# Four transformer layers in one program: layer norm of seven batches moved into the tails of two attention stages, one weight load moved, two inverses split

## Chip, cores and metric

The kernel runs on one core of one Trainium2 chip. The metric is the device time of one execution in microseconds (us); the median of the runs is compared.

## The reference

The input has 8 sequences of 512 tokens with 128 features. Four layers follow, each of an attention and a feed-forward part, and after each part comes a layer norm without weights of the sum with its input:

```python
x = _layernorm(x + _L0_attn_ref(x, ...), axis=-1)   # windowed, softmax over 64 neighbours
x = _layernorm(x + _L0_ffn_ref(x, ...), axis=-1)    # 8 experts and a shared one
...                                                 # layers 1 and 2 likewise
x = _layernorm(x + _L3_attn_ref(x, ...), axis=-1)   # differential attention, 16 heads, rotary
x = _layernorm(x + _L3_ffn_ref(x, ...), axis=-1)    # local attention and gated layers

def _layernorm(x, axis=-1, eps=1e-05):
    m = jnp.mean(x, axis=axis, keepdims=True)
    v = jnp.var(x, axis=axis, keepdims=True)
    return (x - m) / jnp.sqrt(v + eps)
```

## The kernel before

The program is one list of eight stages, `a0 m0 a1 m1 a2 m2 a3 f3` (attention, experts, attention, ...; `f3` is the last feed-forward part). `X` and `Y` hold all eight batches on chip, 128 features by 512 tokens each; `PS` is the accumulator memory in eight banks of 512 columns. A stage reads `X` and writes its sum with the input to `Y[:, b, :]`. Behind each stage stands a block `layernorm` (L68 to L142), which turns `Y` into the next `X`. Stages and blocks are joined by block ends: the next block starts when all engines have finished the last one. Within a block each engine has its own list of instructions, written out by hand, and semaphores between them; an engine works its list in order.

**Layer norm.** For a batch: TensorE multiplies with a matrix of 1/128, which gives the mean in a bank (L95); VectorE subtracts it from `Y` (L118); ScalarE squares into `X` (L138); TensorE makes the variance (L99); ScalarE takes Ln (L132) and Exp with factor -0.5 (L134); VectorE multiplies (L114). The block does this for eight batches, three means ahead. SP, which issues the transfers, starts the next stage's weight loads at the block's start (L3089, L3091). After `m0` and `m2` batch 0 is already normalised within the expert stage by the class `Ahead`, so the block does seven.

**a0.** A loop over batches; the softmax and output part of batch b runs in the body of batch b + 1, and for the last batch in `tail`. There TensorE transposes the logits (`soften`), VectorE masks, takes the maximum and subtracts it (L2022 to L2027), ScalarE takes Exp (L1975) of four pieces, SP writes them skewed to memory (L1733) and reads them back as bands (L1744, two bands in place, so the third read waits for the first band's four turns). TensorE turns sixteen quads of bands (`turn_band`, L1849), VectorE copies each out of its bank (`keep_band`, L2046) and TensorE multiplies (`products`, L1864). `scale`, `turn_o`, `finish` end the batch. At the stage's beginning SP writes zeros to the memory of the bands eight times (L1721), after GpSimd's memsets; VectorE's first copy (L1995) waits for all of them.

**a3.** For each batch b there are eight groups g of four steps st. `pass1` (L1281) scores strips of group g + 2 for their maxima (VectorE, L1505); `pass2` (L1294) scores a step again, shifted by the maxima, in a ring of three banks; ScalarE takes four Exp a step (L1456); `pv` (L1305) multiplies the step before with the values. The list of TensorE in a step is `pass2` 0 and 1, `pass1`, `pass2` 2, `pass1`, `pass2` 3, `pv` of the step before, then whatever is placed at (g, st); the next step's `pass2` follows behind. In the last batch groups 6 and 7 have no `pass1`. Banks 0 to 3 are handed out in two pairs in turn; `pair(releases, turn, n)` waits for the release of the use before. The output part of batch b - 1 is spread over the body of batch b: `sums` at (0, 1), their inverse by ScalarE (L1432 Ln, L1434 Exp) at (0, 2), `products` at (0, 3), `mean_squares` at (1, 3), the inverse root (L1443 Ln, L1445 Exp) at (2, 0), `project_out` at (2, 3). `pass1` of the steps with an inverse waits for the Ln that frees its pair:

```python
if j == 1 and before is not None:
    if (g, st) == INVERT_AT:
        invert(before, bank_of("sums", after))
```

For the last batch all this is in `tail`: `keep_o` (L1427), `sums` and `products` (L1334), VectorE's `combine`, `square`, `mean_squares` (L1348), the inverse root, `normalise`, `project_out` (L1353), `add_x` (L1538).

**f3** starts with 24 small matmuls on its weights (L2598), whose result VectorE and all later matmuls wait for.

**The program's beginning.** SP issues the loads of `X`, the constants and a0's weights on one queue; the block ends when `X` and the constants are there.

## Time and profile before

| | |
|---|---|
| runs | 4425.1, 4422.41, 4424.21 us (median 4424.21) |
| profiled execution | 4420.82 us, span 4418.9 us, mean granted TensorE clock 0.956 |
| busy share of the span | TensorE 87%, VectorE 70%, ScalarE 62%, GpSimd 36% |
| a0 until its layer norm | 0 to 1122.7 us |
| layer norm after a0 | 1122.7 to 1143.4 us |
| a3's end, layer norm, f3's first matmul | 3473.65, 3494.7, 3495.04 us |

The time of an execution includes some 2 us around the span, which runs from the first to the last instruction. PE is TensorE's matmul, PEld its weight load, DVE VectorE, ACT ScalarE, POOL GpSimd, SPq the issue of transfers by SP. PEclk is the granted TensorE clock as a share of 2.4 GHz, so 0.50 is 1.2 GHz. A row of the timeline has the start, the duration, the engine, the line, the operation with what it writes and reads, the number of instructions merged, and in brackets the idle time before it with what ended it.

### The profile page before, as it was taken

Reading aid. Unit: us, or ns where it says so; the run is one execution under the profiler, and the core shown is the slowest. Engines: PE = TensorE matmul, PEld = TensorE weight load, DVE = VectorE, ACT = ScalarE, POOL = GpSimd, SP = SyncE. Lnnn points to the kernel's source line nnn. Section 1 sums busy time; section 2 is a strip of 40 time slices with the busy share of each in tenths; the row PEclk is TensorE's granted clock in tenths of the full one; section 3 lists DMA queues with packets and bytes.
Section 4 is the critical chain, followed back from the end, with each engine's and each line's share of the span. In section 5 each row is a group of like instructions: output and inputs, shape, how many; then the busy total and the mean of one; then the engine's idle time right before and its main releaser. Section 6 shows DMA issues by size and latency. Waiting matters only on the chain. (4 is left out here: it accounts for less than half of the span.)

```text
span 4418.9 us, 70062 instructions
## 1 busy us (share of the span) xinstructions
PE 3828.6 (87%) x24474; PEld 1532.1 (35%) x24474; DVE 3100.5 (70%) x4838; ACT 2747.3 (62%) x4407; POOL 1609.4 (36%) x1140
## 2 busy tenths in 40 slices
PE   5677777776999999997999988888888789999987
PEld 0122222223434444443444432222222244444443
DVE  5899999996566664554555558888889366666664
ACT  7999999996335554225322236777778566666664
POOL 7999999995222220000200001122210143333331
PEclk9999999998899999999999998999999799999999
DMA  1222333334132313331333221111110232222221
GB/s 69 39 35 49 61 60 61 58 41 80 59 81 45 54 27 91 99 99 45 125 102 104 98 73 25 25 25 26 36 33 5 66 78 70 69 70 70 71 69 39
DMA packets 225119, 268.86 MB, mean 61 GB/s; under 512 B 94952, under 2 KB 134248, under 8 KB 223984
## 3 DMA queue, kind: packets, MB, share of 16 engines
q1 hardware_dynamic: 224752, 264.11, 24.8%
q8 instruction: 213, 3.49, 0.3%
q14 instruction: 154, 1.26, 0.1%
HBM read 164.63 MB, written 36.45 MB: 46 GB/s over the span
## 5 line engine op out<-in xcount | busy, mean ns | idle before, releaser
L1776 POOL TENSOR_TENSOR a_dmg<-a_d_pad 128x1856 f32<-128x1856 f32 (+3 forms) x256 | 1002.5, 3972 | 36.3 <-PE PS L1883 21.1
L1456 ACT ACTIVATE a_probs<-PS 128x512 f32<-128x512 f32 x1024 | 539.7, 604 | 225.0 <-PE PS L1294 223.8
L2085 DVE SCALAR_TENSOR_TENSOR a_bond<-a_a_pad,a_pos,PS 128x512 f32<-128x512 f32 (+3 forms) x1024 | 665.2, 714 | 0.3 <-PE PS L1883 0.3
L1505 DVE TENSOR_REDUCE a_mx<-PS 128x2 f32<-128x1024 f32 x512 | 601.7, 1218 | 54.3 <-PE PS L1281 44.7
L592 ACT ACTIVATE m_silu<-PS 128x512 f32<-128x512 f32 x344 | 205.4, 597 | 625.9 <-PE PS L521 624.7
L1965 ACT ACTIVATE a_dmg<-a_dmg,w_a 128x1856 f32<-128x1856 f32 (+3 forms) x256 | 489.7, 1913 | 4.0 <-POOL a_dmg L1776 4.0
L1957 ACT ACTIVATE a_bond<-a_bond 128x1856 f32<-128x1856 f32 (+3 forms) x256 | 466.8, 1823 | 25.9 <-DVE a_bond L2085 24.8
L686 DVE TENSOR_TENSOR m_prod<-m_silu,PS 128x512 f32<-128x512 f32 x344 | 236.3, 687 | 298.4 <-PE PS L525 289.4
L1883 PE MATMUL PS<-a_dmg,w_a 128*32 128x480 f32 (+3 forms) x2048 | 279.9, 620 | 132.6 <-ACT a_dmg L1965 131.8
L1883 PE MATMUL PS<-a_bond,w_a 128*32 128x480 f32 (+3 forms) x2048 | 284.9, 630 | 122.1 <-ACT a_bond L1957 109.3
L521 PE MATMUL PS<-X,w_m 128*128 128x512 f32 x688 | 358.3, 603 | 0.0
L525 PE MATMUL PS<-X,w_m 128*128 128x512 f32 x688 | 355.8, 599 | 0.5 <-DVE m_prod L686 0.5
L533 PE MATMUL PS<-m_hid,w_m 128*128 128x512 f32 x688 | 351.6, 594 | 0.0
L1305 PE MATMUL PS<-a_probs,a_v_aug 128*32 128x512 f32 x2048 | 285.3, 630 | 11.6 <-ACT a_o_raw L1427 11.6
L693 DVE TENSOR_TENSOR m_hid<-m_prod,m_spread 128x512 f32<-128x512 f32 x336 | 235.8, 702 | 66.5 <-DMA m_spread<-scratch 21.4
L1007 ACT ACTIVATE a_probs<-PS 128x512 f32<-128x512 f32 (+1 forms) x384 | 183.9, 524 | 156.8 <-PE PS L886 156.3
L2463 POOL TENSOR_TENSOR f_straight<-f_straight,f_swap 128x512 f32<-128x512 f32 x128 | 162.3, 1268 | 288.2 <-DMA f_swap<-f_crossed 283.4
L1281 PE MATMUL PS<-a_k_str,a_q_str 32*128 32x512 bf16 x1024 | 197.6, 394 | 73.8 <-ACT a_inv L1432 15.0
L1050 DVE TENSOR_REDUCE a_mx<-PS 128x2 f32<-128x1024 f32 (+3 forms) x256 | 204.7, 821 | 74.5 <-PE PS L866 63.9
L1294 PE MATMUL PS<-a_q_max,a_k_str 32*128 32x512 bf16 x1024 | 235.7, 394 | 21.6 <-ACT a_probs L1456 10.1
L1236 POOL TENSOR_TENSOR a_neg_max<-a_mx,a_nil 128x16 bf16<-128x16 f32 x64 | 16.7, 261 | 609.2 <-DVE a_mx L1505 609.2
L2455 POOL TENSOR_TENSOR f_probs<-f_probs,f_inv_tot 128x512 f32<-128x512 f32 x128 | 133.0, 1039 | 281.0 <-DVE f_inv_tot L2772 280.9
(310 smaller groups left out, 6305.4 us busy)
## 6 DMA issues: line engine op xcount, KB each, us to landing
f_swap<-f_crossed SPq DMA_DIRECT2D x512, 64.0 KB, 2.0
m_spread<-scratch SPq DMA_DIRECT2D x152, 192.0 KB, 2.8
m_spread<-scratch SPq DMA_DIRECT2D x208, 128.0 KB, 2.9
scratch<-a_probs SPq DMA_DIRECT2D x64, 256.0 KB, 10.8
f_v_even<-f_v SPq DMA_DIRECT2D x128, 128.0 KB, 2.3
strip_scratch<-a_parts SPq DMA_DIRECT2D x96, 128.0 KB, 2.3
m_spread<-scratch SPq DMA_DIRECT2D x48, 256.0 KB, 3.8
m_spread<-scratch SPq DMA_DIRECT2D x144, 64.0 KB, 2.7
```

Source lines behind the costliest of these rows:

```text
L521: pe.matmul(PS[:, (b * NT + f) % 2, :], W["gate"][:, bass.ts(f, P)], X[:, b, :], start=True, stop=True).then_inc(gate_ready.sem, 1)
L525: pe.matmul(PS[:, 2 + (b * NT + f) % 2, :], W["up"][:, bass.ts(f, P)], X[:, b, :], start=True, stop=True).then_inc(up_ready.sem, 1)
L533: pe.matmul(PS[:, 6 + b % 2, :], W["down"][:, bass.ts(f, P)], hid[:, g % 3, :], start=(f == 0), stop=(f == NT - 1)).then_inc(hid_used.sem, 1)
L686: dve.tensor_tensor(prod[:, g % 2, :], silu[:, g % 3, :], PS[:, 2 + (b * NT + f) % 2, :], ALU.mult)\
L1305: mm = pe.matmul(PS[32 * j:32 * j + 32, 7, :], v_aug[:, st, 4 * j + g // 2, :], probs[:, step % RING, j, :], start=(st == 0), stop=(st == ...
L1456: act.activation(probs[:, step % RING, j, :], PS[:, 4 + v % 3, :], ACT.Exp)\
L1505: dve.tensor_reduce(mx[:, g % 2, tt, 2 * pr:2 * pr + 2], PS[:, bank:bank + 2, :], AX, ALU.max, negate=True).then_inc(maxed.sem, 1)
L1776: return pool.tensor_tensor(dmg[:, n % RING, :, t0:], later, own, ALU.subtract)
L1883: mm = pe.matmul(PS[32 * c:32 * c + 32, bank, t0:], W[wname][:, 32 * k:32 * k + 32], data[:, n % RING, c, t0:], start=(k == 0), stop=(k == 3))
L1957: act.activation(bond[:, n % RING, :, t0:], bond[:, n % RING, :, t0:], GATE)\
L1965: act.activation(dmg[:, n % RING, :, t0:], dmg[:, n % RING, :, t0:], GATE, bias=W["b_dmg"])\
L2085: m = dve.scalar_tensor_tensor(bond[:, n % RING, c, t0:], a_pad[:, g, d + t0:d + T], pos[:, d:d + 1], PS[:, OWN + g, t0:], ALU.add, ALU.su ...
```

## The change

A class `Norm` holds the steps of a layer norm as single calls, to be placed in the lists of another stage. In a0 seven batches (0 to 6, `NORMED` = 7) are normalised in `tail`; in a3 batches 0 to 3 at (6, 0), (6, 2), (7, 0), (7, 2) of the last batch's body and 4 to 6 in its `tail`. The `layernorm` blocks behind these two stages are left with batch 7, with their lead and lag cut to the count. The weights of `m0` get memory of their own from the beginning and are loaded behind a0's by SP at the program's start; those of f3 and of a1 are still loaded in the layer norm block. In all bodies of a3 the Ln of the two inverses stands behind the first Exp of the step (j = 0) and its Exp behind the third (j = 2); both stood behind the second.

```diff
@@ -71,7 +71,8 @@
         s = Stage(nc, ctx)
-        LEAD, LAG, RING = 3, 2, 3
+        count = NB - first
+        LEAD, LAG, RING = min(3, count), min(2, count), 3
@@ -81,7 +82,6 @@
         block = ctx.enter_context(nc.Block())
-        count = NB - first
@@ -140,6 +140,60 @@
                 inverse(b)
+NORMED = NB - 1
+class Norm:
+    RING = 3
+    def __init__(self, s, tag, X, Y, PS, C):
+        self.X, self.Y, self.PS, self.C = X, Y, PS, C
+        self.rstd = s.sb(f"{tag}_norm_rstd", [P, self.RING, T])
...
+        self.bank_of = {}
+    def mean(self, pe, b, bank):
+        self.bank_of[b] = bank
+        pe.matmul(self.PS[:, bank, :], self.C["inv_d"], self.Y[:, b, :], start=True, stop=True)\
+          .then_inc(self.mean_ready.sem, 1)
+    def centre(self, dve, b):
+        dve.wait_ge(self.mean_ready.sem, self.mean_ready.at(b, 1))
+        dve.tensor_tensor(self.Y[:, b, :], self.Y[:, b, :], self.PS[:, self.bank_of[b], :], ALU.subtract)\
+           .then_inc(self.centred.sem, 1)
+    def square(self, act, b):
+        act.wait_ge(self.centred.sem, self.centred.at(b, 1))
+        act.activation(self.X[:, b, :], self.Y[:, b, :], ACT.Square).then_inc(self.squared.sem, 1)
+    def variance(self, pe, b):
+        pe.wait_ge(self.squared.sem, self.squared.at(b, 1))
+        pe.matmul(self.PS[:, self.bank_of[b], :], self.C["inv_d"], self.X[:, b, :], start=True, stop=True)\
+          .then_inc(self.var_ready.sem, 1)
+    def inverse(self, act, b):
+        rstd = self.rstd[:, b % self.RING, :]
+        act.wait_ge(self.var_ready.sem, self.var_ready.at(b, 1))
+        if b >= self.RING:
+            act.wait_ge(self.scaled.sem, self.scaled.at(b - self.RING, 1))
+        act.activation(rstd, self.PS[:, self.bank_of[b], :], ACT.Ln, bias=self.C["eps"]).then_inc(self.logged.sem, 1)
+        act.wait_ge(self.logged.sem, self.logged.at(b, 1))
+        act.activation(rstd, rstd, ACT.Exp, scale=-0.5).then_inc(self.rstd_ready.sem, 1)
+    def scale(self, dve, b):
+        dve.wait_ge(self.rstd_ready.sem, self.rstd_ready.at(b, 1))
+        dve.tensor_tensor(self.X[:, b, :], self.Y[:, b, :], self.rstd[:, b % self.RING, :], ALU.mult)\
+           .then_inc(self.scaled.sem, 1)
@@ -1161,6 +1215,8 @@
         done = s.sig(f"{tag}_done", 1)
+        norm = Norm(s, tag, X, Y, PS, C)
+        LN_AT = {(NG - 2, 0): 0, (NG - 2, 2): 1, (NG - 1, 0): 2, (NG - 1, 2): 3}
@@ -1199,6 +1255,7 @@
                     units += ["neg"] * (st == 1 and (g + 1 < NG or after is not None))
+                    units += ["norm"] * (after is None and at in LN_AT)
@@ -1395,11 +1452,23 @@
                                 turn_max(after, 0)
+                        if after is None and (g, st) in LN_AT:
+                            n = LN_AT[g, st]
+                            if n == 0:
+                                pe.wait_ge(done.sem, done.at(NORMED - 1, 1))
+                            norm.mean(pe, n, pair(norm.logged, n, 1))
+                        if after is None and (g, st - 1) in LN_AT:
+                            norm.variance(pe, LN_AT[g, st - 1])
...
                 pv(b, NG - 1, TT - 1)
+                for n in range(4, NORMED):
+                    norm.mean(pe, n, n)
                 sums(b)
+                norm.variance(pe, 4)
                 products(b)
+                norm.variance(pe, 5)
+                norm.variance(pe, 6)
@@ -1426,10 +1495,12 @@
-            def invert(b, bank):
+            def read_sums(b, bank):
...
                 act.activation(inv[:, :, :], PS[:, bank:bank + 2, :], ACT.Ln).then_inc(sums_read.sem, 1)
+            def invert(b):
@@ -1437,10 +1508,12 @@
-            def invert_rms(b, bank):
+            def read_ms(b, bank):
...
                 act.activation(rms[:, :], PS[:, bank, :], ACT.Ln, bias=W["eps"]).then_inc(ms_read.sem, 1)
+            def invert_rms(b):
@@ -1460,19 +1533,36 @@
                                     keep_o(before, NG - 1)
-                            if j == 1 and before is not None:
+                            if after is None and j == 1 and (g, st - 1) in LN_AT:
+                                norm.square(act, LN_AT[g, st - 1])
+                            if after is None and j == 3 and LN_AT.get((g, st), 0) > 0:
+                                norm.inverse(act, LN_AT[g, st] - 1)
+                            if j == 0 and before is not None:
                                 if (g, st) == INVERT_AT:
-                                    invert(before, bank_of("sums", after))
-                                if (g, st) == SQUARE_AT:
-                                    square(before)
+                                    read_sums(before, bank_of("sums", after))
                                 if (g, st) == RMS_AT:
-                                    invert_rms(before, bank_of("ms", after))
+                                    read_ms(before, bank_of("ms", after))
+                            if j == 1 and before is not None and (g, st) == SQUARE_AT:
+                                square(before)
+                            if j == 2 and before is not None:
+                                if (g, st) == INVERT_AT:
+                                    invert(before)
+                                if (g, st) == RMS_AT:
+                                    invert_rms(before)
...
                 keep_o(b, NG - 1)
-                invert(b, bank_of("sums", None, True))
+                norm.inverse(act, 3)
+                for n in range(4, NORMED):
+                    norm.square(act, n)
+                read_sums(b, bank_of("sums", None, True))
+                invert(b)
+                norm.inverse(act, 4)
                 square(b)
-                invert_rms(b, bank_of("ms", None, True))
+                norm.inverse(act, 5)
+                read_ms(b, bank_of("ms", None, True))
+                invert_rms(b)
+                norm.inverse(act, 6)
@@ -1576,13 +1666,24 @@
                                 add_max(after, 0, pair(), 1 - turn)
+                        if after is None and (g, st) in LN_AT:
+                            pair()
+                            norm.centre(dve, LN_AT[g, st])
+                            if LN_AT[g, st] > 0:
+                                norm.scale(dve, LN_AT[g, st] - 1)
...
                 pair()
+                for n in range(4, NORMED):
+                    norm.centre(dve, n)
+                norm.scale(dve, 3)
...
                 pair()
+                norm.scale(dve, 4)
                 normalise(b)
+                norm.scale(dve, 5)
                 add_x(b, pair())
+                norm.scale(dve, 6)
@@ -1678,6 +1779,7 @@
         y_done = s.sig(f"{tag}_y_done", 1)
+        norm = Norm(s, tag, X, Y, PS, C)
@@ -1924,6 +2026,17 @@
                     soften(b, 1, tt)
+                    norm.mean(pe, tt - 1, tt - 1)
+                norm.mean(pe, 3, OWN)
+                norm.mean(pe, 4, OWN + 1)
+                norm.variance(pe, 0)
+                norm.variance(pe, 1)
+                for n in range(5, NORMED):
+                    pe.wait_ge(norm.logged.sem, norm.logged.at(n - 5, 1))
+                    norm.mean(pe, n, n - 5)
+                    norm.variance(pe, n - 3)
+                for n in range(NORMED - 3, NORMED):
+                    norm.variance(pe, n)
@@ -1970,9 +2083,17 @@
                 to_tanh(b, 7)
+                act.preload_act_table_set("natural_log_exp_and_others")
...
                     act.activation(probs[:, tt, :, :], probs[:, tt, :, :], ACT.Exp).then_inc(exped.sem, 1)
+                for n in range(3):
+                    norm.square(act, n)
+                for n in range(3, NORMED):
+                    norm.inverse(act, n - 3)
+                    norm.square(act, n)
+                for n in range(NORMED - 3, NORMED):
+                    norm.inverse(act, n)
@@ -2124,11 +2245,21 @@
                     soften(b, 1, tt)
+                    norm.centre(dve, tt - 1)
+                norm.centre(dve, 3)
+                norm.centre(dve, 4)
...
                 invert(b)
+                norm.scale(dve, 0)
+                norm.centre(dve, 5)
+                norm.scale(dve, 1)
+                norm.centre(dve, 6)
+                norm.scale(dve, 2)
...
                     keep_band(b, i)
+                    if i + 3 < NORMED:
+                        norm.scale(dve, i + 3)
@@ -3124,7 +3255,21 @@
+        normed_within = ("a0", "a3")
+        loaded_early = {'a0': 'm0'}
+        early_held, early_views = {}, {}
+        def prepare_early(name):
+            behind = loaded_early.get(name)
+            if behind is None or names.index(behind) > last:
+                return []
+            early_held[behind] = ExitStack()
+            early_views[behind] = hold(early_held[behind], behind)
+            return [behind]
         later_views = prepare(names[first])
+        begin_early = prepare_early(names[first])
@@ -3137,6 +3282,8 @@
                     load(sp, made_ahead[names[first]][0])
+                for name in begin_early:
+                    load(sp, name)
@@ -3156,16 +3303,25 @@
                 ahead_held.close()
+            if name == "a1" and "m0" in early_held:
+                early_held["m0"].close()
+            done = NORMED if name in normed_within else 1 if name in made_ahead else 0
...
                 views = later_views
-                layernorm(nc, f"ln{n}", X, Y, PS, C, (), 1)
+                layernorm(nc, f"ln{n}", X, Y, PS, C, (), done)
...
                 later_views = prepare(following)
-                views = hold(held, following) if following else None
-                load_next = [following] if following else []
+                load_next = []
+                if following in early_views:
+                    views = early_views[following]
+                elif following:
+                    views = hold(held, following)
+                    load_next.append(following)
...
                     load_next.append(made_ahead[following][0])
-                layernorm(nc, f"ln{n}", X, Y, PS, C, load_next, 1 if name in made_ahead else 0)
+                layernorm(nc, f"ln{n}", X, Y, PS, C, load_next, done)
+        for weights_held in early_held.values():
+            weights_held.close()
```

## Rows read from the trace of the kernel before

**Rows 1.** Stretches at the program's beginning: length, busy by engine, PEclk, DMA share, GB/s

```profile
10.00:12.00 2.00, 0.69 (x2) 0.50 (x2) 0.14 (x1) 0.00 (x0) 1.15 (x2) 1.00 0.05 21
12.00:22.00 10.00, 2.07 (x2) 0.50 (x2) 0.15 (x2) 0.00 (x0) 0.00 (x0) 1.00 1.02 419
```

**Rows 2.** Timeline of the program's beginning, VectorE's first copy of a0

```profile
22.62 0.69 DVE L1995 COPY a_disp<-PS 128x512 f32<-128x512 f32 x1 [10.48 <-DMA scratch<-a_probs]
```

**Rows 3.** DMA issues by kind: number, size each, median us from issue to landing

```profile
w_m<-m_f_dram SPq DMA_DIRECT2D x1, 968.0 KB, 5.1
```

**Rows 4.** Timeline of a0's tail, from the last exponential to the second quad

```profile
1066.57 1.06 ACT L1975 ACTIVATE a_probs<-a_probs 128x1024 f32<-128x1024 f32 x1 [0.49 <-DVE a_probs L2027]
...
1082.92 1.57 PEld L1849 LDWEIGHTS PS<-w_const,a_band 128*128 128x128 f32 x8 [18.95 <-DMA a_band<-scratch]
...
1084.93 0.69 DVE L2046 COPY a_band_t<-PS 128x512 f32<-128x512 f32 x1 [0.16 <-PE PS L1849]
...
1086.93 0.69 DVE L2046 COPY a_band_t<-PS 128x512 f32<-128x512 f32 x1 [1.31 <-PE PS L1849]
```

**Rows 5.** Stretches: a3's last eight steps, a0's band turning, the layer norm block under way

```profile
3429.90:3439.60 9.70, 7.27 (x50) 1.76 (x49) 0.64 (x2) 8.61 (x17) 1.02 (x4) 0.96 0.01 2
3439.60:3457.00 17.40, 14.67 (x64) 2.00 (x56) 0.00 (x0) 8.89 (x18) 0.00 (x0) 0.50 0.00 0
1083.00:1117.00 34.00, 31.78 (x320) 26.34 (x320) 11.07 (x16) 0.00 (x0) 0.00 (x0) 0.50 0.52 108
1130.00:1140.00 10.00, 9.60 (x23) 3.74 (x21) 5.85 (x9) 9.77 (x17) 0.00 (x0) 1.00 0.00 0
```

**Rows 6.** Timeline of the layer norm after a0, first centre and last scale

```profile
1125.13 0.69 DVE L118 TENSOR_TENSOR Y<-Y,PS 128x512 f32<-128x512 f32 x1 [2.41 <-PE PS L95]
...
1142.67 0.69 DVE L114 TENSOR_TENSOR X<-Y,ln_rstd 128x512 f32<-128x512 f32 x1 [0.55 <-ACT ln_rstd L134]
```

**Rows 7.** Instruction groups in that block: busy us, mean ns of one, idle before

```profile
L132 ACT ACTIVATE ln_rstd<-PS,w_const 128x512 f32<-128x512 f32 x8 | 5.4, 671 | 0.4 <-PE PS L99 0.4
L134 ACT ACTIVATE ln_rstd<-ln_rstd 128x512 f32<-128x512 f32 x8 | 5.0, 629 | 0.3
L138 ACT ACTIVATE X<-Y 128x512 f32<-128x512 f32 x8 | 5.0, 619 | 3.5 <-DVE Y L118 3.5
```

**Rows 8.** Timeline of a3's end: a step at either clock, tail, f3's load and start

```profile
3429.92 2.06 ACT L1456 ACTIVATE a_probs<-PS 128x512 f32<-128x512 f32 x4 [0.32 <-PE PS L1294]
...
3452.21 2.06 ACT L1456 ACTIVATE a_probs<-PS 128x512 f32<-128x512 f32 x4 [1.63 <-PE PS L1294]
...
3457.11 0.60 ACT L1427 ACTIVATE a_o_raw<-PS 128x512 f32<-128x512 f32 x1 [2.83 <-PE PS L1305]
...
3472.96 0.69 DVE L1538 TENSOR_TENSOR Y<-PS,X 128x512 f32<-128x512 f32 x1 [2.17 <-PE PS L1353]
...
3473.94 0.36 SPq L3089 DMA_DIRECT2D w_f<-f_f_dram  x1
...
3495.04 5.25 PE L2598 MATMUL PS<-w_f 128*128 128x1 f32 x24 [3.58 <-PEq L72]
```

**Rows 9.** Instruction groups in a3's tail, the sums and products

```profile
L1334 PE MATMUL PS<-a_o_raw,w_a 128*32 128x512 f32 x32 | 6.0, 925 | 0.7 <-ACT a_o_raw L1427 0.7
```

**Rows 10.** The transfer of f3's second weight tile, behind the large one

```profile
DMA to landing us min/median/max: 13.8/13.8/13.8
```

**Rows 11.** Who waited for a3's first inverse read, L1432: us, times

```profile
  PE PS L1281: 15.0, 7
```

**Rows 12.** Who waited for a3's second inverse read, L1443: us, times

```profile
  PE PS L1281: 11.1, 7
```

**Rows 13.** Six periods of a3's body, from one first inverse to the next

```profile
2765.40:2862.20 96.80, 87.21 (x596) 22.87 (x596) 84.61 (x81) 72.82 (x142) 18.97 (x37) 0.98 0.13 28
...
2964.90:3069.50 104.60, 90.09 (x596) 24.30 (x596) 84.65 (x81) 73.87 (x143) 18.96 (x37) 0.95 0.11 27
...
sum 601.70, PE 531.76 PEld 139.91 DVE 507.99 ACT 442.07 POOL 113.79; mean PE 88.63 PEld 23.32 DVE 84.67 ACT 73.68 POOL 18.96
```

More of the change, by code:

```diff
@@ L142, in _ @@
                 inverse(b)
+NORMED = NB - 1
[4 more added lines that the diff above has]
+        self.rstd = s.sb(f"{tag}_norm_rstd", [P, self.RING, T])
+        self.mean_ready = s.sig(f"{tag}_norm_mean_ready", 1)
+        self.centred = s.sig(f"{tag}_norm_centred", 1)
+        self.squared = s.sig(f"{tag}_norm_squared", 1)
+        self.var_ready = s.sig(f"{tag}_norm_var_ready", 1)
+        self.logged = s.sig(f"{tag}_norm_logged", 1)
+        self.rstd_ready = s.sig(f"{tag}_norm_rstd_ready", 1)
+        self.scaled = s.sig(f"{tag}_norm_scaled", 1)
+        self.bank_of = {}
[26 more added lines that the diff above has]
+           .then_inc(self.scaled.sem, 1)
 class Ahead:
```

## The prediction

> **What bounds the kernel now.** The page first, its busy shares and its slices: the profiled execution spans 4418.9 us and took 4420.82 us as a whole, 3.4 us less than the median of the runs, 4424.21. No engine is full from end to end, and the stages run one after another, so each edit is priced in its own stage. Four places matter.
>
> The start: the DMA engines are all but idle for two microseconds after the first loads, then write zeros at 419 GB/s until DVE's first copy, which has waited 10.48 us for them [rows 1, 2]. Those zeros are the gate.
>
> The tail of the first attention (a0): TensorE waits 18.95 us for the band read, then turns sixteen quads, VectorE idle 1.31 us before most copies but only 0.16 us before the second [rows 4]. The granted clock falls to the lower level when TensorE has nothing to do, and the turning runs at 1.2 GHz from end to end although TensorE shows work in 31.78 of 34 us [rows 5].
>
> The layer norm behind it: one 20 us block, in which ScalarE is the busy engine (9.77 of 10 us once under way [rows 5]): square, Ln and Exp of a batch are 1.92 us [rows 7]. Its last scale starts at 1142.67 [rows 6].
>
> The last attention (a3): its last eight steps score no further strips. ScalarE's four exponentials take 2.06 us and then wait for PE: 0.32 us at the upper clock level, 1.63 us at the lower, which is granted from about 3439.6 on [rows 5, 8]. In the batches before, TensorE stands still at each of the two inverses of a batch until ScalarE has read the bank [rows 11, 12]. The layer norm behind a3 ends into f3, whose first matmuls start at 3495.04, after its own weights were asked for at 3473.94 [rows 8]. The views were read in this order: page, stretches, the timeline at the seams, then who waited for the lines that the diff moves.
>
> **The change, part by part**
>
> *Layer norm after a0 (LN0).* One batch of eight stays. Its chain, all at 1.2 GHz because the turning before it leaves that clock: VectorE's wait for the mean 2.41, centre 0.69, square 0.62, a pair of matmuls at that clock 2.17 (the wait for such a pair in a3's tail [rows 8]), Ln 0.67, Exp 0.63, scale 0.69, some 0.1 of handing over: 8.0 us [rows 6, 7]. It starts where VectorE's wait started, 1125.13 - 2.41 = 1122.72, and ends at 1130.7 in place of 1142.67 + 0.69 = 1143.36: **-12.6 us**. The table load at its head lies under the 2.41 as today.
>
> *The seven batches in a0's tail.* TensorE has them all in its queue ahead of the first band turn, so they cost nothing only if the last variance is through before the read lands at 1082.9. The engines' queues, by the durations above [rows 7]: the three centres between the softmax pieces push the last exponential by 1.1 us, to 1068.7 [rows 4]; ScalarE then owes 7 x 1.92 = 13.4 us, of which the last square comes before three inverses of 1.3, so it is done about 10 us later, at 79; the last variance ends at 80 to 81 with the matmul pairs at 0.84 us (23 matmuls in 9.6 us [rows 5]), two of slack. SP's writes and reads see none of this: the next write waits for the first read. Each scale (0.69) put behind a band copy fits into 1.31 us of VectorE's idle time, but only 0.16 is there after the first: the second copy, the third turn and all reads behind it come **+0.5 us** late. If the cover of two microseconds is gone, each microsecond beyond costs one; if the slack matters not at all it is 0: bounds 0 to +4.
> A row shows what could make it better: in the layer norm block the dense matmuls run at the upper level (1.00 from 1130 to 1140 [rows 5]), so they might hand that level to the turning. The Trainium skill, "TensorE: Matmul & The Clock Gate", Part 1 on the clock gate, says the throttled state is the default and "activity releases the throttle"; by that the turning would start at 2.4 GHz, which is rival E. Against it stands that two microseconds of idle time remain ahead of the turning, and that 34 us of turning never raised the clock [rows 5]. I take no gain.
>
> *Expert weights at the beginning.* 968 KB at 419 GB/s are 2.3 us of the same engines that must write the zeros; the gap from 10 to 12 takes some 1.9 of it [rows 1, 3]: **+0.4 us** (bounds 0 and 2.3). It buys nothing: in LN0 the same load lands 5.1 us after its issue [rows 3], inside the 8.0 us that LN0 still takes.
>
> *Layer norm in a3's last batch.* Each of its last eight steps gets one mean or one variance behind the products in TensorE's queue, and ahead of the next step's scores, for which ScalarE already waits. So the pair is on the path: 8 x 0.84 = 6.7 us. The mean of batch 1 also waits for Ln of batch 0, which ScalarE reaches only after its fourth exponential: +0.8; two other inverses (1.3 us, where TensorE's part hides 1.1) +0.4. Against that I take it that denser matmuls keep the upper level: TensorE's 0.84 more in a step of 2.38 brings it above the share it had here while the clock still held (7.27 of 9.7 us [rows 5]). Then seven steps that now take 3452.21 - 3429.92 = 22.3 would take 7 x 2.38 + 1.2 for two copies = 17.9, and the last one, to the copy at 3457.11, 3.1 in place of 4.9 [rows 8]: -6.2. Sum +1.7. In the tail three means (2.5) stand before the sums where the 0.6 of the copy stood, one variance (0.84) before the products; sums and products take 8 x 0.42 = 3.4 at the upper level where they now take 6.0 [rows 5, 9]; two variances lie under VectorE's combine: +0.1. So a3 ends **+1.8 us** later.
>
> *Layer norm after a3 and f3's weights.* One batch takes 8 us, but f3's load is issued only when that block starts, 3473.94 + 1.8 = 3475.7, and its last part lands 0.4 + 13.8 us later: 3489.9 [rows 8, 10]. What is late next is this load: f3's first matmuls, which need it, start at 3489.9 in place of 3495.04: **-5.1 us net**, the 1.8 included, though the block itself gets 12 shorter.
>
> *Split inverses.* Ln moves ahead of the second exponential, Exp behind the third. ScalarE's sum is the same, but the bank is read one exponential (0.5 us of pitch) sooner, and TensorE waits for just that read: 15.0 us over seven times at one inverse, 11.1 at the other [rows 11, 12], 2.1 and 1.6 each. The stalls keep VectorE from its maxima too. 14 x 0.5 = 7.0 at best, nothing at worst (ScalarE becomes the next to be late behind the first inverse); I take **-5 us**, nearer the best, since ScalarE has 0.3 us of idle in every step to catch up.
>
> Sum: 0.4 + 0.5 - 12.6 - 5.1 - 5 = **-21.8 us**. From 4420.82 that is 4399.0; the median runs lie 3.4 higher, so I predict **4402** against 4424.21. A difference of 0.2% (8.8 us) is about what a measurement of this kernel can tell from none.
>
> **Rivals**
>
> B, the lower clock in a3's end (chance 0.13). The matmuls added do not hold the clock: 17.4 us there are at 0.50 now [rows 5]. Then four steps take 3.69 + 1.7 = 5.4 each where I reckon 3.5 (+7.5), and in the tail three means, a variance, sums and products cost twice as much (+6.5): +14, time 4416, about the same as before. For it: the clock fell in this very place with TensorE busy three quarters of the time. Against: a full-array pair is added to each step.
>
> C, slower (0.06). The bodies of a3 are paced by the clock as much as by work: with the same 596 matmuls a period takes 96.8 us at a mean clock of 0.98 and 104.6 at worst, six take 601.7 where 6 x 96.8 = 581 [rows 13], so 21 us are lost already. Ln now delays exponential two, Exp delays exponential four, and TensorE, which waits for each, gets two short stops in place of one long one. If the clock falls at them in every body: 7 x 7.8 - 21 = +34, and no -5: 4402 + 5 + 34 = 4441. It decides from five of seven bodies on. Against: the stop for the bank, the longest, gets shorter.
>
> D, the inverses save nothing (0.12): ScalarE, not the bank, is next behind them. 4402 + 5 = 4407.
>
> E, a0's turning inherits the upper clock (0.09): of a quad's 2.0 us the copy's 0.69 stays and the rest halves, to some 1.35 [rows 4], the reads are issued earlier by what the first eight quads save, and the 8 us of LN0 shrink by 2 x 1.3: about -10, 4392.
>
> **How the numbers follow.** The forecast (4402) has 0.60; D 0.12, E 0.09, B 0.13, C 0.06. The range goes from E to B, 4391 to 4416, which leaves out C and half of B, and takes in the bounds of the inverses and of the weights. Faster by over 0.2%: forecast, D and E, 0.81; within 0.2%: B, 0.13; slower: C, 0.06.
>
> **What would show it.** Right: the layer norm block after a0 is 8 us long and TensorE's first band turn still starts on the DMA, not on a variance; DVE's first copy at about 23.0; the granted clock in a3's last eight steps stays at 1.00 with steps of 3.2 to 3.9 us; TensorE in f3 starts on the DMA of the weights, with nothing else left in the block for 5 us; the waits on the two inverse reads fall to some 1.6 and 1.1 us each. Wrong: 0.50 in those steps (B), a band turn that waits for a variance, the zeros ending later than 23.5, periods of the a3 bodies over 102 us (C), or f3's weights landing much sooner than 14 us after issue.

## The result, and the profile after

The kernel after took 4390.43 us (median of 3 runs, 4388.46 to 4394.06) against 4424.21: ratio 0.9931, interval 0.9915 to 0.9946. Faster, as forecast, but by 33.8 us where 21.8 were reckoned; 4390.4 lies 0.6 us below the range. A second comparison of the same two kernels, among the experiments, gave 26.6 us.

The timeline of the kernel after, at the places that the forecast named; on the left the start and the length in us, in brackets how long the engine had been idle and what ended that:

```profile
23.39 0.69 DVE L2116 COPY a_disp<-PS 128x512 f32<-128x512 f32 x1 [11.17 <-DMA scratch<-a_probs]
...
1081.13 1.13 PE L181 MATMUL PS<-X,w_const 128*128 128x512 f32 x2 [0.28 <-ACT X L177]
1082.39 1.09 PE L1951 MATMUL PS<-w_const,a_band 128*128 128x128 f32 x8
...
1090.92 1.12 PE L1951 MATMUL PS<-w_const,a_band 128*128 128x128 f32 x4 [4.05 <-DMA a_band<-scratch]
...
1121.99 2.04 PE L95 MATMUL PS<-Y,w_const 128*128 128x512 f32 x2 [1.06 <-PEq L1720]
...
1128.96 0.69 DVE L114 TENSOR_TENSOR X<-Y,ln_rstd 128x512 f32<-128x512 f32 x1 [4.21 <-ACT ln_rstd L134]
...
3401.17 2.06 ACT L1529 ACTIVATE a_probs<-PS 128x512 f32<-128x512 f32 x4 [0.32 <-PE PS L1351]
...
3447.51 0.36 SPq L3220 DMA_DIRECT2D w_f<-f_f_dram  x1
...
3454.53 0.69 DVE L114 TENSOR_TENSOR X<-Y,ln_rstd 128x512 f32<-128x512 f32 x1 [4.21 <-ACT ln_rstd L134]
...
3461.66 3.58 PE L2729 MATMUL PS<-w_f 128*128 128x1 f32 x16 [8.55 <-DMA wb_f<-f_b_dram]
```

These lines answer to [rows 2, 4, 6, 8]. The first copy is 0.77 us later. The first band turn starts on its read, as forecast: the read landed at 1082.35, the last variance was through at 1082.26. So of the two microseconds of slack 0.1 was left in this trace (0.1 to 2.7 in the ten traces with the layer norm inside), and the turn starts no later than before. The block behind a0 runs from 1121.99 to the first matmul of m0 at 1129.98 [rows 6]: 8.0 us. f3's first matmuls wait for their weights alone: 14.15 us after the load's issue, 6.4 us after the last scale. From the first exponential of a3's last eight steps (3401.17, before 3429.92 [rows 8]) to the issue of f3's load it is 46.3 us; before it was 44.0.

Stretches of the kernel after (length, busy time of TensorE matmul, its weight loads, VectorE, ScalarE, GpSimd, then granted clock, transfer share, GB/s): the band turning in three parts, a3's last steps, two periods of a3's body and the sum over six:

```profile
1082.40:1086.90 4.50, 4.12 (x64) 3.32 (x64) 3.82 (x7) 2.44 (x4) 0.00 (x0) 1.00 1.23 136
1086.90:1090.90 4.00, 0.00 (x0) 0.00 (x0) 1.07 (x2) 0.00 (x0) 0.00 (x0) 0.87 1.06 253
1090.90:1116.10 25.20, 25.08 (x256) 20.68 (x256) 8.30 (x12) 0.00 (x0) 0.00 (x0) 0.50 0.37 91
...
3411.00:3431.00 20.00, 16.20 (x81) 3.98 (x82) 3.87 (x6) 15.67 (x31) 0.00 (x0) 1.00 0.00 0
...
2752.50:2847.80 95.30, 85.98 (x596) 22.32 (x596) 84.62 (x81) 73.67 (x142) 19.04 (x37) 1.00 0.12 29
...
2944.80:3048.20 103.40, 90.17 (x596) 24.22 (x596) 84.65 (x81) 73.69 (x142) 19.04 (x37) 0.95 0.10 27
...
sum 586.40, PE 522.38 PEld 138.10 DVE 507.88 ACT 442.52 POOL 114.16; mean PE 87.06 PEld 23.02 DVE 84.65 ACT 73.75 POOL 19.03
```

Against [rows 5]: four quads are turned at the upper level, twelve at the lower after a wait of 4 us, and a3's last steps, 17.4 us of which were at 0.50, are at 1.00. Against [rows 13]: six periods take 586.4 where they took 602.7 from inverse to inverse (the windows of those rows begin a microsecond late); the worst one is about as bad as before (103.4 against 104.6), but only one is over 100 where three were, and the same 3576 matmuls count 522.4 us of work where they counted 531.8. Who waited for the two bank reads in the kernel after, in us and times, one line for each read, against [rows 11, 12]:

```profile
  PE PS L1338: 11.5, 7
...
  PE PS L1338: 7.7, 7
```

That is 1.64 and 1.10 us each, 0.5 less, to the tenth as forecast.

Where the two profiled executions part (spans 4418.9 and 4386.7), by the starts of the layer norm blocks and of the stages behind them: the start -1.1 us by the end of a0 (later first copy, slower bodies, a tail 4.1 shorter), the block behind a0 -12.6, m0 +2.8, m2 +1.7 (536.7 us here, 539.0 in the second trace of before below, 538.3 in the one after), a3 -17.4 (-19.7 until its last eight steps, +2.3 from there on), the block behind a3 and f3's weights -7.0, f3 and the store +1.2, the rest +0.1. The forecast had +0.9, -12.6, 0, 0, -3.2 (inverses -5, last batch +1.8) and -6.9 there (the -5.1 net of that 1.8). So a3, a0's tail and m0 are to be explained.

### The profile page after: what moved, and what is told of

The parts are those of the page before. It is cut to its first block and busy times, and to the rows that moved or that the text cites. A ratio compares the mean times of both kernels' runs of the same rounds, so it can differ in the third digit from the quotient of the medians.

```text
span 4386.7 us, 70075 instructions
## 1 busy us (share of the span) xinstructions
PE 3812.9 (87%) x24474; PEld 1529.9 (35%) x24474; DVE 3096.5 (71%) x4838; ACT 2748.1 (63%) x4407; POOL 1611.1 (37%) x1140
## 5 line engine op out<-in xcount | busy, mean ns | idle before, releaser
L1985 PE MATMUL PS<-a_bond,w_a 128*32 128x480 f32 (+3 forms) x2048 | 280.5, 621 | 125.4 <-ACT a_bond L2070 113.8
L1362 PE MATMUL PS<-a_probs,a_v_aug 128*32 128x512 f32 x2048 | 275.2, 609 | 11.9 <-ACT a_o_raw L1496 11.9
```

The costliest lines, as they stand in the source:

```text
L1362: mm = pe.matmul(PS[32 * j:32 * j + 32, 7, :], v_aug[:, st, 4 * j + g // 2, :], probs[:, step % RING, j, :], start=(st == 0), stop=(st == ...
L1985: mm = pe.matmul(PS[32 * c:32 * c + 32, bank, t0:], W[wname][:, 32 * k:32 * k + 32], data[:, n % RING, c, t0:], start=(k == 0), stop=(k == 3))
```

## Experiments

The kernels with the split undone, with the split alone and with each layer norm back in its block ran on one chip (the kernel before there: 4424.94 us). The kernel after once more, f3's weights early, the matmuls behind a0 and m0's weights late ran on another (4419.07), the other four later on that one again (4422.09). The kernel after did not run beside the first four, so what they lose against it is known only by way of the kernel before.

**Undo the split, or do it alone.** In the kernel after:

```diff
-if j == 0 and before is not None:
+if j == 1 and before is not None:
     if (g, st) == INVERT_AT:
         read_sums(before, bank_of("sums", after))
+        invert(before)
+    if (g, st) == SQUARE_AT:
+        square(before)
     if (g, st) == RMS_AT:
         read_ms(before, bank_of("ms", after))
-if j == 1 and before is not None and (g, st) == SQUARE_AT:
-    square(before)
-if j == 2 and before is not None:
-    if (g, st) == INVERT_AT:
-        invert(before)
-    if (g, st) == RMS_AT:
         invert_rms(before)
```

> The kernel after, with both inverses of an a3 batch whole again behind the second exponential (all else as after). Theory, read from the trace after: the split is what shortened a3's bodies, 16 us where 5 were forecast, 1.5 per period from the earlier read and the rest from stretches at the lower clock that no longer occur. Then the time is 4390 + 16 = 4406, the six periods between first inverses sum to about 602 us and the waits on the two bank reads are near 2.1 and 1.6 us each again. The forecast's own size: 4395, periods 591. Rival D, the split saves nothing and a3's bodies got faster for another reason: 4390, periods 586.

Measured: 4416.56 us, ratio to before 0.9983 (0.9974 to 0.9992). The other way round, the split put into the kernel before, with nothing else:

> The kernel before with the split inverses alone. Theory: 4424 - 16 = 4408, six periods of a3 near 586 us, two or three stretches at the lower clock in its bodies where before has seven. The forecast's size: 4419, periods 598. Rival D: 4424, periods 603. Second rival, the two parts only work together (the bodies' clock depends on when a3 starts): between 4412 and 4424 here although undoing the split in the kernel after costs 16.

Measured: 4412.9 us, 0.9963 (0.995 to 0.9977). Undone, the split loses more than the theory's 16 us: 8.4 us of gain are left where the kernel after has 26.6 or 33.8. Alone it gives 12.0 us, between the forecast's size and the theory, and inside the range of the second rival, that the parts do not simply add. Both are far from 5 us. The six periods of a3 in the first, a stretch of that trace:

```profile
2759.50:3369.20 609.70, 540.21 (x3576) 139.94 (x3576) 508.68 (x486) 443.13 (x848) 114.11 (x222) 0.95 0.12 27
```

and in the second:

```profile
2764.90:3354.20 589.30, 525.59 (x3576) 138.76 (x3576) 507.94 (x486) 442.54 (x848) 114.15 (x222) 0.98 0.12 28
```

The same matmuls take 14.6 us less of TensorE's time, and what is left of the periods (609.7 - 540.2 and 589.3 - 525.6) falls from 69.5 to 63.7. The bodies of the first, whose code is that of the kernel before, are even 7 us slower than there, which I had not expected.

**Is it the splitting or the place?** Both parts of an inverse together, but behind the first exponential:

```diff
 if j == 0 and before is not None:
     if (g, st) == INVERT_AT:
         read_sums(before, bank_of("sums", after))
+        invert(before)
     if (g, st) == RMS_AT:
         read_ms(before, bank_of("ms", after))
+        invert_rms(before)
...
-if j == 2 and before is not None:
-    if (g, st) == INVERT_AT:
-        invert(before)
-    if (g, st) == RMS_AT:
-        invert_rms(before)
```

> The kernel after, with each inverse of an a3 batch whole (Ln and Exp together) but where the split has its Ln, behind the first exponential. It tells the place from the splitting. If the earlier read of the bank is what counts, TensorE's waits for the two reads stay at 9.9 and 6.6 us over six batches, as after (12.9 and 9.5 where both stand behind the second exponential), the six periods sum to 586 to 592 us and the time is 4391. If splitting counts too, because the second exponential now comes 2 us late where it was 1 and TensorE stands still for it: waits for exponentials back at 4.7 us or more in place of 2.0, periods of 592 to 600 us, 4396 to 4404. If the clock falls in the one longer stop as it did before: 603 to 610, 4407 and more.

Measured: 4393.62 us, 0.9936 (0.9921 to 0.9952), six periods 589.5. TensorE's waits in them, by who was waited for (us in total, times, longest):

```profile
PE PS L1338 <- ACT a_inv L1501: 9.9, 6, 1.7
...
PE PS L1338 <- ACT a_rms L1514: 6.6, 6, 1.1
...
PE PS L1351 <- ACT a_probs L1529: 2.1, 12, 0.2
```

All three as after (9.9, 6.6 and 2.0; before 12.9, 9.5 and 4.7). The earlier read of the bank is everything; that Exp stands apart from Ln buys nothing that shows. The forecast had counted one exponential's pitch from the earlier read, so its cause holds; its size does not.

**A second trace of each kernel.** The kernel before, unchanged:

> The kernel before, unchanged, profiled once more as a control for two readings that vary between executions. A tail of a0 near 66 us here while kernels of the same call with the layer norm inside have 61 to 63 would put the shorter tail down to the change; a tail near 62 to 63 here would put it down to the execution or the chip. The six periods of a3 should again sum to 600 us or more, with 530 us or more of TensorE at work in them: theory, the gain beyond the forecast's 5 us in a3 is time that the same 3576 matmuls take less at a higher mean clock.

Measured: 4412.9 us in that one execution. Its six periods:

```profile
2761.30:3364.20 602.90, 532.23 (x3576) 139.98 (x3576) 507.95 (x486) 443.12 (x847) 113.83 (x222) 0.97 0.12 27
```

The kernel after, unchanged:

> The kernel after, unchanged, as a control in the same call as the three below: 4390 as before. What it tells: how far one profiled execution of the same program differs from another. Theory: the 4.1 us that a0's tail was shorter in the trace after belong to that execution (its scratch transfers landed sooner), not to the change; the tail, from the last tanh to the layer norm, should lie anywhere from 62 to 67 us, nearer 65. Rival, the clock that the layer norm's matmuls hand to the first four band quads shortens the tail: 62 again, and under 64 in every kernel with the layer norm inside.

Measured: 4392.44 us (4389.22 to 4397.87), 0.9938 (0.9922 to 0.9955), six periods 585.9. Over all traces, the six periods of a3 divide so:

| the bank is read | executions | TensorE at work | the rest |
|---|---|---|---|
| behind the second exponential | 3 (before twice, split undone) | 531.8, 532.2, 540.2 | 69.5 to 71.0 |
| behind the first | 11 (all others) | 521.8 to 529.0 | 63.1 to 64.1 |

The rest, the waits, is the same to some microsecond wherever the code is the same, and the change takes 6 to 7 us of it, six batches of the seven. The time at work varies by 7 us between executions of the same body code, but its two ranges don't meet. Over the fourteen traces it goes with the mean granted clock of the six periods: 540.2 us at 0.95, 532 at 0.97, 529.0 to 525.6 at 0.98, 522.5 to 521.8 at 0.99.

The tail of a0, from the last tanh to the layer norm behind it, in us:

| | without the layer norm inside | with it |
|---|---|---|
| the first pair | 65.9 | 61.8 |
| the first chip of the experiments | 66.0, 66.2 | 67.0, 65.2 |
| the other chip | 62.6 | 61.5, 62.4, 61.9, 62.6, 62.2, 62.1 |

On the first chip it is about 66 us either way, on the other about 62 either way; on which the first pair ran is not recorded. So my reading of the first pair, that the layer norm shortens the tail by 4.1 us, falls, and so does the rival that the handed-on clock does (over 64 with it in two executions). The tail goes along with its scratch writes, whose median from issue to landing is 9.5 us in the first trace after, 10.8 before, 11.8 in the kernel with the longest tail, and 10.3 in the second trace of before; on the first chip it is 10.8 to 11.8, on the other 9.3 to 10.3.

**Each layer norm back in its block.** a0's tail and block as before, all else as after (the calls placed in the tail go too):

```diff
...
-normed_within = ("a0", "a3")
+normed_within = ("a3",)
```

> The kernel after with a0's layer norm whole again in its own block (no layer norm work in a0's tail; the early expert weights, the split and a3's part stay). Forecast's sizes: the block 12.6 longer, the tail 0.5 shorter: 4390.4 + 12.1 = 4402.5. Theory, by the trace after: the tail also loses the 4.1 us that it gained (65.6 us from the last tanh to the block again, 61.45 with the layer norm inside), and m0 and a1 give back the 3 us by which they got longer: 4390.4 + 12.6 + 4.1 - 3 = 4404. Rival, the tail's 4.1 us come from transfers that vary from run to run and not from the layer norm: the tail stays near 61.5 us, 4400. First eight band quads at 1.2 GHz again in every case.

Measured: 4407.02 us, 0.9959 (0.9946 to 0.9973), above all three expectations; block 20.3 us in place of 8.0, tail 66.2. Some 12 us of the gain lie in the block; by the whole time, 9 to 16, by which comparison of the kernel after is taken. And a3's last batch as before, with the early bank reads:

```diff
...
-normed_within = ("a0", "a3")
+normed_within = ("a0",)
```

> The kernel after with a3's layer norm whole again in its own block (split inverses and a0's part stay). Forecast: 5.1 us lost, 4395.5: a3 ends 1.8 earlier, f3's weights are hidden behind the 20 us block again. Theory by the trace after: 4.6 lost, 4395, with the granted clock in a3's last eight steps back at the lower level and the six periods of its bodies unchanged near 586 us. Rival, part of the 16 us in the bodies comes from this part: periods over 590 and 4398 or more. Other rival, B in another place (the layer norm's matmuls buy nothing in f3): 4390.

Measured: 4399.88 us, 0.9944 (0.993 to 0.9957), by the whole time 2 to 9 us lost where 5.1 were forecast. From the layer norm ahead of a3 to the one behind it 834.5 us, and 834.1 in the kernel with the early reads alone; with the layer norm inside nine executions lie from 832.0 to 838.0, mean 834.5. By the whole stage the layer norm in the last batch seems to cost nothing, but the bodies ahead of it vary by more than it could cost. From the first exponential of the last eight steps to the layer norm block it is 40.7 to 45.0 us in the four traces without it, mean 43.4, and 46.0 to 48.8 in the ten with it, mean 47.0: it costs some 3.5 us, 2.3 in the first pair, where +1.8 was forecast. The upper level mostly held there, but not always: in three of the ten (the split undone, a0's layer norm back, the filled turning) one or two of these steps took 5.1 to 5.2 us at a mean clock of 0.57 to 0.77, and then it rose again.

**f3's weights earlier.** 5142 of the 8598 float columns in a tile of their own, loaded in the layer norm block ahead of a3:

```diff
...
-layernorm(nc, f"ln{n}", X, Y, PS, C, (), done)
+layernorm(nc, f"ln{n}", X, Y, PS, C, ["f3_early"] if following == "a3" else (), done)
...
```

> The kernel after, with 60% of f3's float weights (5142 of 8598 columns) asked for already in the layer norm block ahead of a3, the rest where they are. Forecast's step: f3's first matmuls wait for their weights, 14.2 us after the issue, while the block of one batch is through in 8; with 40% left to load the landing is under 8 us after the issue and f3 starts when the block ends: 6.1 us earlier, 4384. Rival, f3 has another start-up bound behind the weights (set-up on the other engines, or the clock: TensorE rests less and the first periods are as long): less than 2 us gained, 4389.

Measured: 4386.46 us (4381.94 to 4391.79), 0.992 (0.9903 to 0.9936), 6.0 us under the kernel after beside it, though the intervals overlap. Its timeline:

```profile
3452.23 0.36 SPq L3220 DMA_DIRECT2D w_f<-f_f_dram  x1
...
3460.41 0.77 PE L2729 MATMUL PS<-w_f_early 128*128 128x1 f32 x3 [2.58 <-PEq L72]
```

f3 now starts 8.2 us after the issue, 0.5 us behind the last scale of the block, and what ends the wait is the border of the blocks, no transfer: the forecast's step, that behind the short block f3's weights are late, is shown, with its price of 6 us (14.1 and 13.9 us from the block's first mean to f3 in the two traces of after, 8.1 here).

**m0's weights and m0's start.** m0's load back in the block behind a0:

```diff
-loaded_early = {'a0': 'm0'}
+loaded_early = {}
```

> The kernel after, with m0's expert weights loaded in the layer norm behind a0 again and not at the program's beginning. Forecast: they land inside the 8 us that the block still takes, so nothing is lost there, and the start gets 0.4 us back: 4390. Theory by the trace after: the zeros' 0.76 us back, VectorE's first copy at 22.6, m0 starting 8.0 us after the block as now: 4389.7. Rival, the load is late in the short block, as f3's is: m0 starts later by up to 5 us, 4394.

Measured: 4389.9 us, 0.9936 (0.9919 to 0.9954). VectorE's first copy starts at 22.83 where the kernel after beside it has 23.47, and m0 starts 7.98 us after the block as ever: the early load costs 0.6 us and buys nothing, as forecast. And four matmuls that nothing needs in the block behind a0 (`fill` multiplies batch 0 of `X` into bank 4):

```diff
...
 for b in range(LEAD):
     mean(b)
+fill(1)
...
 for b in range(count - LEAD, count):
     variance(b)
+fill(3)
```

> The kernel after, with four matmuls that nothing needs in the single-batch layer norm behind a0 (one behind the mean, three behind the variance, into a bank that is free), in time in which TensorE waits. Theory: m0 starts 3 us slower in the kernels with the short block because TensorE comes to it from a block with 4 us of work in 8, and reaches the upper clock later (7 us after its first matmul against 4.3 behind the full block; first expert product 21.5 us after the start against 18.45). With the filling m0 gets about 2 to 3 us of that back: 4388, the first expert product 18.5 to 19.5 us after the start. Rival, the clock at m0's start is set otherwise (the pause at the border of the blocks, the turning before): 21.5 stays, 4390.

Measured: 4392.0 us, 0.9936 (0.992 to 0.9951). m0 takes 125.4 us to its layer norm there (126.6 in the last kernel below, which has them too), and the block itself gets 0.4 longer (8.4). In the eight executions with the short block it takes 126.1 to 129.7, mean 127.7, in the four with the full one 124.9 to 126.1, mean 125.5. So about 2 us of the block's 12.6 are lost again in m0, and TensorE's work in the block gives 1 to 2 of them back there. The upper level comes 5.3 to 7.8 us after m0's first matmul with the short block, 4.4 to 4.7 us after it with the full one, and 3 us ahead of it with the added matmuls. The 21.5 us to the first expert product of the first trace are the longer of two cases (18.5 to 18.6 in six of the eight), and on the whole time nothing shows.

**Does the clock make the turning slow?**

```diff
 turn_band(b, 0)
 turn_band(b, 1)
+pe.wait_ge(norm.logged.sem, norm.logged.at(2, 1))
 for i in range(QUADS):
     products(b, i)
+    for _ in range({4: 9, 8: 5, 12: 2}.get(i + 2, 0)):
+        pe.matmul(PS[:, 2, :], C["inv_d"], X[:, NB - 1, :], start=True, stop=True)
     if i + 2 < QUADS:
         turn_band(b, i + 2)
```

> The kernel after, with 9, 5 and 2 matmuls that nothing needs, of 512 columns each, ahead of the fifth, ninth and thirteenth quad of the band turning in a0's tail, where TensorE waits for reads. Theory, the clock is what makes the turning slow, and it falls in the 3 to 5 us wait ahead of the fifth quad: with TensorE at work there the quads run at 1.2 us a piece in place of 2.0 as far as the reads allow, and the tail is 4 to 5 us shorter, about 58, 4386. Rival, the clock falls all the same (turning does not hold it): the matmuls take twice their time, the tail is 2 to 4 us longer, 65, 4394. Second rival, the reads bound the turning from the ninth quad on: upper clock, and a tail of 61 to 62, 4391.

Measured: 4391.04 us, 0.9927 (0.9911 to 0.9942), tail 61.1 where the others on that chip have 61.5 to 62.6. Stretches of this kernel (length, TensorE's busy time, clock, transfers): four quads, the first nine added matmuls, the rest:

```profile
1083.90:1088.30 4.40, 3.99 (x64) 1.00 1.28 133
1088.30:1096.10 7.80, 7.80 (x22) 1.00 0.93 190
1096.10:1117.00 20.90, 20.67 (x271) 1.00 0.31 89
```

The clock half of the theory holds: with work in the waits all sixteen quads run at the upper level, 1.15 us a piece in place of 2.0. The time half was spoilt by a wrong size: such a matmul counts 0.87 us at that level, twice what I had reckoned, so the nine fill 7.8 us where TensorE would have waited 4. With half as many some 4 us might be had, an estimate from the last four quads, which start at 1111.49 although their read had landed at 1107.27; that was not tried.

**What the experiments point to**, in one kernel: f3's weights early, m0's late, the added matmuls behind a0.

> The kernel after with 60% of f3's weights loaded ahead of a3, m0's weights back in the layer norm behind a0, and that block's four idle matmuls. Sum of what each gave in its own place: 5.9 at f3's start, 0.7 at the beginning, 1.5 to 2 at m0's start: 4392.4 - 8 = 4384 (4390.4 - 8 = 4382 against the first runs). Rival, with the weights' load in a block that is now full of matmuls m0 waits for the weights: 4386 or more, with TensorE's first matmul of m0 later than 8.4 us after the block began.

Measured: 4385.05 us (4381.03 to 4397.37), 0.9922 (0.9905 to 0.9939): 37 us below the kernel before there, and 7.4 below the kernel after on the same chip, though these intervals overlap. f3 starts 8.1 us and m0 8.2 us after their blocks began. Against the early f3 weights alone (0.992) it adds nothing that can be measured.

## Why the prediction was right, and where it was short

- *The block behind a0, -12.6*: right, 20.6 to 8.0 us. That it hands nothing on was unsaid and wrong: m0 loses 2 us. That it is because TensorE comes to it from little work at the lower level, and not from dense work at the upper, fits what the added matmuls gave back, but on the whole time nothing shows.
- *a0's tail, +0.5*: right within what can be told, and the first turn did start on the read; but the slack was overestimated, 0.1 us of two in the first trace. The first pair's 4.1 us are the difference of two executions, not of two kernels. Rival E's premise came true, the turning inherits the upper level (four quads in nine of the ten traces, two in the one with the latest read), but not its price: four quads save 0.8 us each and then wait 4.05 us for the next read, where 0.79 stood before; the level is lost there. I had not seen that the read of the second band piece, which no turning releases, comes next. Nor does the third follow the turning: SP issues it at 1089.58, 0.5 us behind its last write and 3.3 us after the first four turns (before: 1089.33, also 0.5 us behind that write).
- The Trainium skill, "TensorE: Matmul & The Clock Gate", Part 1 on the clock gate, says "activity releases the throttle". The turning with filled waits agrees, at 1.00 throughout. The kernel after does not show it: TensorE is at work in 25.08 of 25.20 us of turning there, and the level stays at 0.50.
- *Early expert weights, +0.4*: 0.6 to 0.8.
- *Layer norm in a3's last batch, +1.8*: 2.3 in the first pair, some 3.5 over all traces. The upper level was kept as assumed, with steps of 3.4 to 4.2 us, but for one or two steps in three of ten traces; rival B's lower level to the end of the stage did not come.
- *f3's weights, -5.1 net*: right, f3 starts 14.15 us after the load's issue (14.2 reckoned).
- *Split inverses, -5*: this is the step that failed, as a size. Until its last eight steps a3 is 19.7 us shorter in the first pair, and 17.1 in the mean over two traces of before and the nine with both the early read and the layer norm inside. The waits did what it said, 0.5 us a read and 6 to 7 us in all, at the upper bound of 7. But it priced the matmuls at a fixed length, and they are not: with shorter waits the same 3576 matmuls take 522 to 529 us where they took 532, at a mean granted clock of 0.98 to 0.99 in place of 0.97. Rival C had the mechanism, shorter or longer stops move the bodies' clock, with the wrong sign. Rival D is refuted by undoing the split. The sign set for C, a period over 102 us, could tell nothing: before has two such periods and the kernel after one.

The terms as measured over all traces: start +0.7, tail about -0.3, block -12.6, m0 +2.2, a3 834.5 less 847.1 (mean of two) = -12.6 (-17.1 until the last eight steps, +4.5 from there on), f3's start -7.0: -29.6, between the two comparisons of -33.8 and -26.6. One more stretch, priced at nothing by the forecast, moved: f3 from its first matmul to the end took 923.9 and 922.2 us in the traces of before, and 925.0 to 930.5 in those nine, 4.7 more in the mean, with which the sum is -24.9. It is 929.1 and 926.7 us, too, in the two kernels whose block behind a3 is whole, so the short block is not the cause; no run shows what is. So that the forecast's 21.8 comes near the second comparison is in part luck: a3's bodies gave 12 us more than priced, and the last batch, m0 and f3 took 9 to 10 of them back. Left open: why undoing the split makes a3's bodies slower than before's (540 us of work against 532), and what decides which bodies lose the upper level.

## What to carry to other kernels

Where TensorE waits at a regular place in a loop, price a shorter wait twice: by the wait, and by what the matmuls behind it take at either level of the clock; here the second was worth as much as the first. When a block in front of a stage gets short, look for the load that was issued in it, and for the clock that it handed on. And before a gain in one pair of traces is explained, trace both kernels again: 4 us in a0's tail were not the change's.

## What the runs showed of the hardware

Transposes of 128 columns with products of 8 columns ran 25 us at the lower level with no gap to be seen in the profile, and 21 us at the upper level, seven added matmuls among them, when they came from dense matmuls and their waits were filled with such. The scratch writes of the kernel after landed 9.5 us after issue in one execution and 9.3 in another, those of the kernel before 10.8 and 10.3, and 11.8 in a third kernel on another chip: a microsecond or two that no instruction explains.
